# The weight's two parts summed in the bank by TensorE, and the first slots in another order

## The edit

The sparse add on GpSimd is gone. TensorE waits for the dequantised part and for the loads, and for each of the eight blocks of a weight tile it makes two plain products with the identity, of w_deq and of w_nat, that accumulate in the bank. The weight's first tile goes through TensorE, ScalarE and VectorE at the end of slot 1, as the other tiles do in their slots, where before it had places of its own in slot 2. On GpSimd one doubling of layer 1 (level 7) moves from before slot 1 into it, one of layer 2 (level 6) from slot 1 to slot 2, the carry of stage 0 goes behind the two roots, and the root of tile 8 goes ahead of the tables. On VectorE tile 8's statistics, the low parts of Wout and W1 and the first weight_lo change places. The preparation of W2's fourth layer moves from slot 3 to slot 4.

```diff
--- before.py
+++ after.py
@@ -188,7 +188,8 @@
         if n == 3:
             take(PAIR0, ("prep", "W1", 2))
             take(PAIR1, ("prep", "W1", 3))
-            take(ACC, ("prep", "W2", 3))
+        if n == 4:
+            take(PAIR0, ("prep", "W2", 3))
         if c is not None:
             for j in range(FT):
                 take((FF0, FF1)[j % 2], ("W1", c, j))
@@ -353,7 +354,7 @@
         xhat_ready = [sem(f"xhat_ready{i}") for i in range(2)]
         xr_biased = sem("xr_biased")
         x_hi_ready = sem("x_hi_ready")
-        w_ready, w_hi_ready = sem("w_ready"), sem("w_hi_ready")
+        w_hi_ready = sem("w_hi_ready")
         vec_step = sem("vec_step")
 
         def front_buffer(t):
@@ -497,12 +498,6 @@
                                         ALU.add).then_inc(state_ready, 1)
                 nc.gpsimd.tensor_tensor(state[:, l, st, 1:2], turned[:, 0, 1:2], turned[:, 1, 0:1],
                                         ALU.subtract).then_inc(state_ready, 1)
-
-            def add_ortho(w):
-
-                pool.wait_ge(deq_ready, w + 1)
-                pool.wait_ge(w_loaded[w % 2], 32 * (w // 2 + 1))
-                nc.gpsimd.tensor_tensor(w_nat[w % 2], w_deq[w % 2], w_nat[w % 2], ALU.add).then_inc(w_ready, 1)
 
             power_steps = [0]
 
@@ -559,7 +554,7 @@
                 table_steps[0] += 2
                 pool.wait_ge(table_step, table_steps[0])
 
-            TABLES = {1: [(1, 8), (2, 6)], 2: [(2, 7)], 3: [(2, 8)], 4: [(3, 6), (3, 7)], 5: [(3, 8)]}
+            TABLES = {1: [(1, 7), (1, 8)], 2: [(2, 6), (2, 7)], 3: [(2, 8)], 4: [(3, 6), (3, 7)], 5: [(3, 8)]}
             assert SHARED_LEVELS == 6 and LEVELS == 9 and LAYERS == 4
             root_w(0, 0)
             root_w(0, 1)
@@ -580,13 +575,12 @@
             square(5)
             square(6)
             root(0, 0)
+            square(7)
             root_w(0, 7)
-            square(7)
             square(8)
+            root_w(0, TILES_PER_CHUNK)
             pool.wait_ge(tables_shared, 1)
             double_table(6, 1)
-            double_table(7, 1)
-            carry(0)
             for n in SLOTS:
                 m, g, fr = mixer_of(n), final_of(n), fronts_of(n)
                 mid, w = middle_of(n), weight_of(n)
@@ -594,13 +588,10 @@
                     root(0, m)
                 if n == 1:
                     root(1, 0)
-                    root_w(0, TILES_PER_CHUNK)
+                    carry(0)
                 if n == 2:
-                    add_ortho(0)
                     for q in after(fronts_of(1)[1]):
                         root_w(0, q)
-                if w is not None and w > 0:
-                    add_ortho(w)
                 for f in fr[:1]:
                     for q in after(f):
                         root_w(0, q)
@@ -807,7 +798,8 @@
                 if mid is not None and not filling(n):
                     norm_middle(mid)
                 if n == BACK:
-                    act.wait_ge(w_ready, OT)
+                    b, k = TURN["weight", OT - 1, 1]
+                    act.wait_ge(filled[b], k + 1)
                 if n in CONVERT:
                     for i in range(LAYERS):
                         b, k = TURN["prep", "W2", i]
@@ -834,25 +826,24 @@
                             win_out(win_of(n))
                         if j in (1, 2) and fr:
                             front_out(fr[0], j - 1)
-                        if n == 2 and j == 1:
-                            weight_out(0)
-                        if n == 3 and j == 1:
-                            prep_out("W1", 2)
-                            prep_out("W1", 3)
-                            prep_out("W2", 3)
                 if mid is not None and filling(n):
                     norm_middle(mid)
                 if g is not None and filling(n):
                     normalise(2, g, n)
                 if n == MID:
                     middle_out(mid)
+                if n == 3:
+                    prep_out("W1", 2)
+                    prep_out("W1", 3)
+                if n == 4:
+                    prep_out("W2", 3)
                 for f in fr[:1] if n > 1 else []:
                     norm_ahead(f)
                 for f in fr[1:]:
                     front_both(f)
                 if mid is not None and n > MID:
                     middle_out(mid)
-                if w is not None and w > 0:
+                if w is not None:
                     weight_out(w)
                 if g is not None:
                     b, k = TURN["final features", g]
@@ -1051,7 +1042,8 @@
                 nib = nibbles_in[w % 2]
                 off = offsets[w % 2]
                 if w > 1:
-                    dve.wait_ge(w_ready, w - 1)
+                    b, k = TURN["weight", w - 2, 1]
+                    dve.wait_ge(filled[b], k + 1)
                 vv.tensor_scalar(off[:, :, 0], nib, 15, None, ALU.bitwise_and).then_inc(offsets_ready, 1)
                 vv.tensor_scalar(off[:, :, 1], nib, 4, 15, ALU.logical_shift_right,
                                  ALU.bitwise_and).then_inc(offsets_ready, 1)
@@ -1151,6 +1143,7 @@
                              ALU.mult).then_inc(tables_shared, 1)
             power_wait(7)
             double_table(7, 0, 1)
+            tiles_stats(fronts_of(1)[:1])
             power_wait(8)
             double_table(8, 0, 1)
             rotate(0)
@@ -1160,12 +1153,14 @@
             stats(1, 0)
             prep_lo("W1", 0)
             prep_lo("W1", 1)
-            tiles_stats(fronts_of(1))
+            tiles_stats(fronts_of(1)[1:])
             rotate(1)
             activations_lo(0)
             scanned = scan(1)
             unpack(0)
             turn_back(1, scanned)
+            prep_lo("Wout", 0)
+            prep_lo("Wout", 1)
             add_mlp(0)
             stats(1, 1)
 
@@ -1185,9 +1180,6 @@
                                          ALU.subtract).then_inc(drained[b], 1)
                 if m is not None and n != BACK:
                     stats(0, m)
-                if n == 2:
-                    prep_lo("Wout", 0)
-                    prep_lo("Wout", 1)
                 before = back_of(n - 1)
                 if before is not None:
                     residual("back", 1, before)
@@ -1195,7 +1187,7 @@
                     if w is not None and w > 0:
                         unpack(w)
                     before = weight_of(n - 1)
-                    if before is not None and mid is None and n > 2:
+                    if before is not None and mid is None:
                         weight_lo(before)
                     if n == 2:
                         front_stats(fronts_of(1)[1])
@@ -1231,9 +1223,6 @@
                     scanned = scan(m)
                 if n == 2:
                     front_stats(fr[0])
-                if n == 3:
-                    prep_lo("W1", 2)
-                    prep_lo("W1", 3)
                 if c is not None and split_ff(c):
                     ff_lo(c, 0)
                     ff_lo(c, 1)
@@ -1247,12 +1236,13 @@
                     residual("back", 0, bk)
                 if c is not None and split_ff(c):
                     ff_lo(c, 3)
+                if n == 3:
+                    prep_lo("W1", 2)
+                    prep_lo("W1", 3)
                 if filling(n):
                     add_mlp(c)
                 if mlp_of(n + 1) is not None:
                     stats(1, mlp_of(n + 1))
-                if n == 2:
-                    weight_lo(0)
                 if c is not None and not filling(n):
                     add_mlp(c)
 
@@ -1392,9 +1382,15 @@
                 last.then_inc(full, 1)
 
             def weight_transpose(w):
-                pe.wait_ge(w_ready, w + 1)
+                pe.wait_ge(deq_ready, w + 1)
+                pe.wait_ge(w_loaded[w % 2], 32 * (w // 2 + 1))
                 for u in range(2):
-                    width_transpose(("weight", w, u), w_nat[w % 2], u)
+                    ps, full = claim("weight", w, u)
+                    for i in range(KH):
+                        cols = slice((u * KH + i) * P, (u * KH + i + 1) * P)
+                        mm(ps[:, i * P:(i + 1) * P], w_deq[w % 2][:, cols], ident[:, :], start=True, stop=False)
+                        last = mm(ps[:, i * P:(i + 1) * P], w_nat[w % 2][:, cols], ident[:, :], start=False, stop=True)
+                    last.then_inc(full, 1)
 
             def mlp_tokens(c):
                 pe.wait_ge(mixed, c + 1)
@@ -1489,11 +1485,10 @@
                     if not split:
                         pe.wait_ge(yn_hi_ready, c + 1)
                         mlp_in(0, 1)
-                    if n == 2:
-                        weight_transpose(0)
                     if n == 3:
                         prep("W1", 2)
                         prep("W1", 3)
+                    if n == 4:
                         prep("W2", 3)
                     for f in fr[:1]:
                         front_in(f)
```

## The program it belongs to

```python
x = x + L0_attn(layernorm(x))      # x: 2 x 2048 x 1024, float32
# L0_attn: h = x Win^T + bin (1024 -> 128), then 4 layers of
#   h += scl * sconv(silu(layernorm(h)))     a scan along the sequence with a complex decay
#   h += silu(layernorm(h) W1^T + b1) W2^T + b2        (128 -> 512 -> 128)
#   and layernorm(h) Wout^T + bout (128 -> 1024)
low, high = base_packed & 15, base_packed >> 4 & 15
w = (interleave(low, high) - 8) * scales + w_ortho     # 1024 x 1024
x = x + layernorm(x) w^T
```

## Where the time went without the edit

| | |
|---|---|
| median of 3 runs | 874.24 us (872.38 to 874.32) |
| the profiled execution | 873.65 us, span 871.9 us |
| TensorE busy, whole span | 814.4 us (93%) |
| VectorE, ScalarE, GpSimd busy | 672.5, 485.6, 374.1 us |
| TensorE busy from 40 to 75 us, granted clock | 25.56 us of 35, 0.85 |
| from 75 to 100 us | 18.44 of 25, 0.93 |
| from 100 to 125 us | 21.64 of 25, 1.00 |
| from 125 to 150 us | 21.63 of 25, 0.86 |
| from 150 to 225 us | 65.49 of 75, 1.00 |
| from 250 to 300 us | 49.54 of 50, 1.00 |
| scans on VectorE (L1087) | 64, mean 1334 ns |
| table doublings, sparse adds on GpSimd | L551 to L557, L505 |

### Profiler output for the unedited kernel

How to read it: one execution, slowest core, us unless ns; L and a number is a source line. 1 busy time by engine, 2 the same in 40 slices (tenths; PEclk the granted TensorE clock), 3 DMA queues, 4 the chain that set the end, 5 groups by cost and what they waited for, 6 DMA issues and landing times.

```text
span 871.9 us, 12378 instructions
## 1 busy us (share of the span) xinstructions
PE 814.4 (93%) x4042; PEld 641.4 (74%) x4042; DVE 672.5 (77%) x1357; ACT 485.6 (56%) x866; POOL 374.1 (43%) x534
## 2 busy tenths in 40 slices
PE   5777888888999999999999999999999999999998
PEld 5744655666778787877878788877777777888886
DVE  6879899999687988888887878788888885543441
ACT  6665676686466656675566655565555555311211
POOL 5887796665444434353443444222222223121210
PEclk9979999999999999999999999999999999999999
DMA  9312222311221112221222201111111111122111
GB/s 330 130 39 71 71 87 85 109 50 48 74 73 65 60 45 74 73 73 50 73 73 73 73 8 42 49 49 49 48 50 49 49 50 48 49 97 85 61 73 48
DMA packets 18709, 61.12 MB, mean 70 GB/s; under 512 B 1939, under 2 KB 3030, under 8 KB 18646
## 3 DMA queue, kind: packets, MB, share of 16 engines
q1 hardware_dynamic: 18596, 60.32, 19.8%
q10 hardware_dynamic: 50, 0.01, 0.0%
HBM read 43.55 MB, written 16.78 MB: 69 GB/s over the span
## 4 chain that ended last, share of the span: by engine, by line
PE 64%; DVE 15%; ACT 7%; POOL 7%; issue 6%; DMA 0%; DVEq 0%; ACTq 0%; POOLq 0%
PE bank L1299 13%; PE bank L1301 13%; PE bank L1300 12%; PE bank L1293 4%; PE bank L1366 3%; ACT normed L640 3%; PE bank L1279 3%; DVE bn_w L966 3%; PE bank L1478 2%; PE bank L1286 2%; DVE ff_rest L1027 2%; PE bank L1520 2%; PE bank L1472 2%; PE bank L1473 2%; PE bank L1516 2%
## 5 line engine op out<-in xcount | busy, mean ns | idle before, releaser
L1299 PE MATMUL bank<-w_hi,x_hi 128*128 128x512 f32 x508 | 209.1, 412 | 0.0
L1301 PE MATMUL bank<-w_hi,x_lo 128*128 128x512 f32 x508 | 201.2, 396 | 0.0
L1300 PE MATMUL bank<-w_lo,x_hi 128*128 128x512 f32 x508 | 200.6, 395 | 0.0
L993 DVE TENSOR_TENSOR xr<-bank,xr 128x512 f32<-128x512 f32 x128 | 86.4, 690 | 84.1 <-PE bank L1301 84.0
L483 POOL TENSOR_TENSOR rstd<-var,minus_half 128x4 f32<-128x4 f32 x72 | 77.2, 1072 | 166.5 <-DVE var L986 166.3
L466 POOL TENSOR_TENSOR rstd_w<-var_w,minus_half 128x1 f32<-128x1 f32 x64 | 49.8, 778 | 213.2 <-DVE var_w L973 212.8
L640 ACT ACTIVATE normed<-bank,shift,rstd 128x128 f32<-128x128 f32 x288 | 107.3, 464 | 20.4 <-POOL shift L485 20.3
L1301 PEld LDWEIGHTS bank<-w_hi,x_lo 128*128 128x128 f32 x508 | 95.7, 188 | 23.3
L631 ACT ACTIVATE xhat<-xr,shift_w,rstd_w 128x1024 f32<-128x1024 f32 x32 | 39.8, 1243 | 128.1 <-POOL shift_w L470 128.1
L1300 PEld LDWEIGHTS bank<-w_lo,x_hi 128*128 128x128 f32 x508 | 96.0, 189 | 19.6
L1299 PEld LDWEIGHTS bank<-w_hi,x_hi 128*128 128x128 f32 x508 | 95.6, 188 | 19.2
(11 more groups left out here) (153 smaller groups left out, 1612.9 us busy)
## 6 DMA issues: line engine op xcount, KB each, us to landing
xr<-in_L_attn_x_dram SPq DMA_DIRECT2D x32, 512.0 KB, 4.1
out_dram<-xr SPq DMA_DIRECT2D x32, 512.0 KB, 2.9
xin<-in_L_attn_x_dram SPq DMA_DIRECT2D x24, 512.0 KB, 3.3
x_first<-in_L_attn_x_dram SPq DMA_DIRECT2D x8, 512.0 KB, 6.1
xr<-in_L_ffn_w_ortho_dram SPq DMA_DIRECT2D x8, 512.0 KB, 3.4
xr<-n_L_ffn_base_packed_dram SPq DMA_DIRECT2D x8, 256.0 KB, 3.8
W_nat<-in_L_attn_W_dram SPq DMA_DIRECT2D x1, 1024.0 KB, 8.2
z<-in_L_attn_Win_dram SPq DMA_DIRECT2D x1, 512.0 KB, 7.5
```

The source lines that it names most:

```text
L993: vv.tensor_tensor(at, bank[b][:, :], at, ALU.add).then_inc(drained[b], 1)
L1299: mm(ps, hi, w_h, start=first, stop=False)
L1300: mm(ps, hi, w_l, start=False, stop=False)
L1301: return mm(ps, lo, w_h, start=False, stop=last)
```

## Expected

The last 620 us are TensorE-bound and unchanged, so only the fill can move the end: -2.2 + 0.9 - 1.2 - 2.3 + 0.3 + 2 - 1.7 = -4.2 us, so 870.0 us, range 864.5 to 874.5.

## Timing with the edit

The edit cost 1.2% of the run time.

The changed kernel takes 883.05 us (median of 4 runs, 882.8 to 884.92) against 874.28 us; the ratio is 1.0118, 95% interval 1.0097 to 1.0139. It is slower by 8.8 us, and lies above the range of the prediction.

The account below looks back on a forecast made before the run.

Parts of the forecast that it names:

- slots 4 to 8: Sixteen products for eight transposes add about 1 us of TensorE; ScalarE's w_hi copy waits: 0.4 us a slot, 2 us lost.
- Start, -2.2 us and 0.9 us back: Slot 1: ScalarE's 2.26 us wait for GpSimd's rstd goes, about 2.2 us; new weight transposes and copies cost 0.9 us.
- Slot 2, dequantisation and scans: Without GpSimd's adds beside them, VectorE's dequantisation and scans save 3.4 to 3.9 us; an added doubling leaves 1.2 us net.
- Slot 3, -2.3 us: TensorE's 1.72 us wait for W2's fourth layer goes, W1_lo fills a VectorE wait: 2.3 us gained, 0.3 back in slot 4.
- The clock, -1.7 us: Less idle time may restore granted clock (0.85 at 40 to 75 us, 0.86 at 125 to 150 us): 1 to 2 us.
- The prediction's own other side, 877 us: Weight step holds ScalarE 1 us in eight slots, removed adds were hidden, slot 2 stays as long: 877 us; slower 0.14.

## Afterwards

### Why the prediction was wrong

**The main cause: a plain float32 product with the identity is two matmuls, and a weight tile needs sixteen of them.** The prediction counted sixteen products as sixteen matmuls, one more microsecond of TensorE per tile, and put 0.9 us on slot 1 and 2 us on slots 4 to 8 for it; measured, the products cost 14.9 us. The trace shows 32 matmuls of 0.11 us, 3.6 us for 0.9 us, so 2.7 us more in each of eight tiles. With the sum moved to TensorE and nothing reordered the kernel took 884.4 us against 873.86 us, the whole loss. With the changed kernel's order and no add on GpSimd, 8 matmuls per tile (transposes of the dequantised part alone), 16 (products of that part alone) and 32 (both parts) took 868.17, 871.74 and 883.05 us. This is the step that failed, and the trace of the kernel before had what it needed. Its timeline in slot 3, the plain products with the eight blocks of Win:

```profile
106.89 1.95 PE L1366 MATMUL bank<-xT,WinT 128*128 128x128 f32 x16
```

Eight blocks are sixteen matmuls there, and those with W2T come in pairs too, while the transposes are one matmul for each block (eight of L1293, 1.04 us). The prediction took its price from the transposes.

The Trainium skill ("FP8 and Floating Point Precision", section "TensorE Precision Notes") says that true FP32 takes four passes through the array. The trace shows no passes, but two matmuls of 111 ns per product of 128 columns; an estimate from that page, four times 128 columns at one column per cycle of the full clock of 2.4 GHz, is 213 ns, and the trace has 222 ns.

**How it reached the end.** The prediction had the path right, ScalarE's copy of w_hi ahead of the next normalisation, and TensorE's idle time: 1.09 us ahead of the transposes of the normalised tokens in slot 4 of the kernel before. Half of the products fit into that in part. These are the starts of the mixer's activation, each from one execution; all rows but the third leave the sparse part out and have no adds:

| stage | 1 | 2 | 3 | 4 | 5 | 8 | 9 |
|---|---|---|---|---|---|---|---|
| new order, 8 matmuls per tile, us | 49.18 | 69.95 | 89.65 | 106.69 | 122.28 | 170.15 | 186.20 |
| new order, 16 | 49.72 | 71.40 | 91.01 | 108.96 | 124.94 | 172.57 | 189.49 |
| new order, 32 (the changed kernel) | 49.49 | 73.07 | 92.77 | 112.19 | 130.18 | 182.64 | 201.22 |
| old order, 8 matmuls per tile | 50.93 | 71.06 | 88.99 | 107.39 | 122.84 | 169.89 | 185.94 |

From stage 4 to stage 9 the kernel with 16 matmuls took 80.53 us, the two with 8 took 79.51 us (new order) and 78.55 us (old order): 1 to 2 us for what the prediction had priced at 0.4 us a slot, 2 us in all. From stage 5 to stage 8 it was level with the same order at 8 (47.63 against 47.87 us), but there the latter's granted clock was 0.84 between 139 and 147 us and its own 1.00. By stage 4 it had lost 2.3 us more, most of it in slots 1 and 3. The other half doesn't fit. In slot 4 of the changed kernel the normalisation starts at 126.11 us behind the second copy, 2.56 us later than in the kernel before (123.55 us), and the transposes behind it 2.57 us later. In the slot that makes the last tile, the features for Wout are transposed right behind the products (195.29 us), ScalarE's work on them (196.48 us) stands ahead of the next normalisation, and stages 8 to 9 lose 2.5 us. Against the same order with 8 matmuls the 32 cost 15.0 us up to stage 9, of 8 x 2.7, about 21 us of added work. How this splits between ScalarE's copies and TensorE's queue is open: with the copies moved behind the normalisations the kernel took 889.95 us, as VectorE then waited for them.

**Start, -2.2 us and 0.9 us back.** The wait of 2.26 us for GpSimd's rstd did go, but the activation of stage 0 came 1.9 us later (35.64 us for 33.72 us) and the gain was 1.4 us at stage 1. The new weight step at the end of slot 1 took 3 us back and not 0.9, again by the number of matmuls: stage 2 is 1.57 us late, and from stage 1 to stage 2 the new order needs 20.77, 21.68 and 23.58 us with 8, 16 and 32 matmuls per tile, the kernel before 20.61 us.

**Slot 2, dequantisation and scans.** The gross gain, forecast at 3.4 to 3.9 us, was right: 2.88 to 0.81 us and 4.52 to 2.45 us, 4.1 us. It is the best part of the change, and it isn't due to the new order. With the adds taken out of the kernel before and its order kept (the sparse part is missing from that result), the time fell from 872.88 to 868.61 us, 4.3 us, and 3.9 us of it show between stages 2 and 3 (21.82 to 17.93 us). The prediction netted it down to 1.2 us for the doubling put into this slot. In the new order the slot took 19.70 us, with 8 matmuls per tile or with 32: 2.1 us less than before, so the move of the doubling and what went with it took back 1.8 us and not 2.2 to 2.7. In the changed kernel GpSimd did run behind in slot 2, with its rstd at 87.24 us where VectorE's variance was ready by 84.3 us.

**Slot 3, -2.3 us.** The wait of 1.72 us for W2's fourth layer is gone from slot 3, but the reordering as a whole gained nothing: with the order changed and the adds left on GpSimd the kernel took 874.15 us (ratio 1.0007, 0.9995 to 1.0019), and with no adds 868.17 us in the new order against 868.61 us in the old one. That nothing is a sum of parts, by one execution of each: with 8 matmuls per tile and no adds, the new order against the old one gained 1.1 us up to stage 2, lost 1.8 us in slot 2, gained 1.4 us in slot 3 (18.40 to 17.04 us, where the prediction had 2.3) and lost 1.0 us between stages 4 and 9, of which 0.85 us lie in slot 6, where its granted clock was 0.84 (139 to 147 us) and the other's 1.00. The prediction's gains at the start and in slot 3 came, smaller than forecast. What each single move gave and took wasn't tried.

**The clock, -1.7 us.** The granted clock did rise, from 0.85 to 0.90 between 40 and 75 us and from 0.86 to 1.00 between 125 and 150 us, while the stages of the second stretch went by slower. The size was plausible: of the 33 executions of the kernel before that ran beside the experiments, the seven with a mean granted clock of 0.992 took 870.60 to 871.42 us, and the fourteen with 0.984 to 0.986 took 873.67 to 875.18 us; the four of the changed kernel had 0.992 to 0.996. So some of the difference between the kernels, 3 us at most by these figures, is the clock's, on the side of the changed kernel. What raised it isn't shown. It bears on the adds too: between executions at 0.992, taking them out of the kernel before gave about 3 us (867.66 and 867.84 us), not 4.3.

**The account.** The new order with the adds left on GpSimd, 0.3 us more than before (873.86 to 874.15 us, within the noise); the adds out of it, 6.0 us less (to 868.17 us; 4.3 us in the old order); the products for the transposes, 14.9 us more (to 883.05 us; 15.8 us in the old order). The sum is 9.2 us slower, and 8.8 us was measured against the executions taken beside the changed kernel. The prediction's own other side, 877 us, had the right place, TensorE's longer weight step, and charged 1 us a slot where the products cost 14.9 / 8, about 1.9 us.

### What to carry to other kernels

Before work goes to an engine that has idle time, count its instructions for that very form from a row of the same kernel: here a transpose is one matmul and a plain float32 product is two, so the two parts of a sum made by products cost four times the transposes. Idle time absorbed only part of what was added, and less of the next portion: the first 8 extra matmuls per tile are about 7 us of TensorE's work and cost 3.6 us in all, the next 16 are about 14 us and cost 11.3 us. And an engine's work that looks hidden may still be worth removing for what it does to its neighbour: eight adds on GpSimd cost 4.3 us in the old order, and 3.9 us of that show in the one slot where VectorE's dequantisation and scans ran beside them. What the adds cost there through GpSimd's own list, where they stand ahead of other work, isn't priced apart. Last, a new order that moves the end by nothing need not be without effect: here its parts gained and lost 1 to 2 us each.

### What the runs showed of the hardware

Beside GpSimd's add of 1024 columns, VectorE's dequantisation of int32 to float32 in SBUF took 2.88 us for 0.82 us and a pair of scans 4.52 us for 2.45 us; with the adds out of the same kernel both had their short times. The adds in slot 2 of the kernel before, which started with them:

```profile
68.72 2.35 POOL L505 TENSOR_TENSOR xr<-xr 128x1024 f32<-128x1024 f32 x1
...
75.11 3.35 POOL L505 TENSOR_TENSOR xr<-deq_odd,xr 128x1024 f32<-128x1024 f32 x1
```

The Trainium skill ("GPSIMD Engine Reference", section "8. Key points") says that GpSimd shares its SBUF interfaces with VectorE and contends with its instructions in a 2-port mode or with two SBUF inputs. The trace agrees for the scans of slot 2, whose two inputs, decay and z, lie in SBUF. For the dequantisation, which reads one tensor, it shows the longer time and not the mode.

It doesn't happen at every meeting: in slot 4 of the kernel before, an add of 2.36 us ran from 124.70 us beside VectorE's w_lo, which reads a bank, and its statistics, and each pair of these took 1.28 us, as elsewhere.
